# Local attention: the mask matmuls move from before the score matmuls to behind them

## The chip, the cores and the metric

The kernel runs on one core of a Trainium2 chip. The metric is the device time of one execution in microseconds (us); the median of three runs stands for the kernel. One further execution was recorded by the hardware profiler, and everything that is read from rows below belongs to that execution.

## The reference

The model works on one sequence of 2048 tokens with 128 channels: a recurrent block, a stack of six layers with local attention, a full attention block, and the stack of six layers once more, with the same weights. The change lies in the local attention of the two stacks, which is this, cut to what matters:

```
WINDOW = 32; HEADS = 16; DIM_HEAD = 64; DEPTH = 6
# q, k, v: (b, HEADS, n, DIM_HEAD), normalised and rotated
bk2, bv2 = look(bk), look(bv)          # each window of 32 sees itself and the one before: 64 keys
mask = (it < jb) | (it > jb + w) | (jb == -1)
sim = einsum('bhwie,bhwje->bhwij', bq, bk2) * QK_SCALE
sim = where(mask, -finfo(sim.dtype).max, sim)
attn = softmax(sim, -1)
out = einsum('bhwij,bhwje->bhwie', attn, bv2)
x = out @ Wo + x                       # then a gated feed-forward layer, added to x
```

## The kernel before

A stack works through its layers in turns. A turn takes 256 tokens in two halves of 128 tokens, j=0 and j=1; there are 8 turns to a layer, 48 to a stack, 96 in all. The order of the work is written out by hand, one program per engine: `tensor_turn` for TensorE (PE), `scalar_turn` for ScalarE (ACT), `vector_turn` for VectorE (DVE), `gpsimd_turn` for GpSimd (POOL), `sync_turn` for the queue of SyncE (SP), which issues the DMAs. They are tied together by semaphores alone (`Signal.wait` at L52), and TensorE's instructions run in the order that stands there.

In each half turn TensorE transposes probabilities (L814), projects (L767), transposes q and k (L779), attends (L829, 64 matmuls of 64 rows by 32 columns of the array), transposes q and k once more (L779), does one half of the feed-forward layer (L878 in j=0, L871 and L872 in j=1), transposes the context (L842), computes the scores of the next 128 tokens (L793 and L800), projects the context out (L850), transposes the residual (L858) and projects again (L767).

`scores` is the function that changes. Its result lies in two banks of PSUM, one for each half of the heads. First it waits for room, for q and k (`qkT_sb`), and lets its own semaphore `settled` count on. Then two mask matmuls in bf16 (L793) write a selection matrix times the masks over each bank whole (`start=True`): zero where a key is seen, -1e30 where it is not. Then 64 float32 score matmuls (L800: 8 pairs of heads, 4 windows, 2 halves) add 32 queries by 64 keys each (`start=False`). The profile shows a float32 matmul of this shape as two matmuls with a weight load each, so a block of scores is 128 matmuls there. The last one of the function counts `s_ps`, for which DVE waits (L1193: the maximum).

What masks are taken depends on the half. In j=0 the number of the mask is known when the program is built, and each mask matmul takes 64 rows of the array (64x128). In j=1 it is a register (the first group of tokens has another mask), the matmuls take all 128 rows, and two register instructions of PE's sequencer work out the address.

Behind the scores stands `project_out` (L850). It waits for the context that ACT has copied (`cT_sb`, L1063), and in j=0 ahead of it for the weights (L908: a register instruction, then a wait, then `settle`).

The DMAs that matter here are those of `copy_values` (L710, L711, L713): ten for each half turn, issued one after the other by SP as soon as `attend` has released the buffer.

Of the kernel before, what the change touches and what calls it, by code (L numbers as in the profile page):

```python
# [23 lines left out]
DH = 64  # L24
HP = H // 2
INNER = H * DH
WIN = 32
NW = P // WIN
# [456 lines left out]
def at(index):  # L485

    return slice(index, index + 1) if isinstance(index, int) else bass.ds(index, 1)


def build_window_stack(nc, nth, chain, settle, ps, xtok, ident, sel32, sel, minus_half, small, d, sem, add_phase,  # L490
# [4 lines left out]
    with ExitStack() as mem:  # L495
        def sb(name, shape, dt=F32):
            return mem.enter_context(nc.sbuf_tensor(f"f{nth}_" + name, shape, dt))
# [7 lines left out]
        masks = sb("masks", [P, 2, 512], BF16)  # L505
# [13 lines left out]
        qT = sb("qT", [P, HP, P])  # L519
        kT = [sb(f"kT{i}", [P, HP, WIN + P]) for i in range(2)]  # L520
# [94 lines left out]
    def wide_slot(use):  # L615
        b = 2 * (wide_uses.index(use) % WIDE_SLOTS)
        return ps[:, b:b + 2, :].rearrange("p b n -> p (b n)")
# [4 lines left out]
    def wait_room(pe, turn, use):  # L622

        order, uses, step = (wide, wide_uses, WIDE_SLOTS) if use in wide_uses else (narrow, narrow_uses, 2)
        i = uses.index(use)
        what, j, ahead = order[i - step]
        released[what](pe, turn + (ahead - order[i][2] - (1 if i < step else 0)), j)
# [93 lines left out]
    def tensor(pe):  # L721
# [18 lines left out]
        for u in range(2):  # L740
            transpose_qk(pe, base, 0, u)
            qkT_sb.wait(pe, base, 2 * u + 1)
        scores(pe, base, 0, 0)
        xs_sb.wait(pe, base + 1, 0)
        project(pe, base + 1, 0, "v")
# [36 lines left out]
    def scores(pe, turn, j, which):  # L782


        wait_room(pe, turn, ("s", j))
        dst = wide_slot(("s", j))
        qkT_sb.wait(pe, turn, 4 * j + 3)
        settle(pe)
        for h2 in range(2):
            rows = slice(DH * h2, DH * h2 + DH)  # L790
            if not isinstance(which, int):
                rows = slice(0, P)
            pe.matmul(dst[:, 512 * h2:512 * h2 + 512], sel[rows, :],  # L793
                      masks[rows, at(which), :].rearrange("p a n -> p (a n)"),
                      start=True, stop=False, skip_group_check=True)
        for hp in range(HP):
            for w in range(NW):
                for h2 in range(2):
                    rows = slice(DH * h2, DH * h2 + DH)
                    last = pe.matmul(dst[WIN * w:WIN * (w + 1), 512 * h2 + DH * hp:512 * h2 + DH * (hp + 1)],  # L800
                                     qT[rows, hp, WIN * w:WIN * (w + 1)],
                                     kT[j % 2][rows, hp, WIN * w:WIN * (w + 2)],
                                     start=False, stop=True, skip_group_check=True)
        last.then_inc(s_ps.sem, 1)

    def transpose_probabilities(pe, turn, j):
# [75 lines left out]
    def tensor_turn(pe, turn, step, layer, g):  # L882
        done = nth * LOADS + 1
        for j in range(GT):
# [12 lines left out]
            else:  # L897
# [3 lines left out]
                for c in range(3):  # L901
                    if c != 1:
                        wait_room(pe, turn, ("ff", c // 2))
                    grow(pe, turn, c)
            transpose_context(pe, turn, j)
            scores(pe, after, soon, 1 if j < GT - 1 else ((g + 1) % NG + (NG - 1)) // NG)
            if j == 0:
                pe.wait_ge(wo_ld, (layer + done) * 16)  # L908
# [1079 lines left out]
```

## Time and profile before

| what | value |
|---|---|
| median of three runs | 5546.33 us (5543.03 to 5546.79) |
| profiled execution | 5546.02 us |
| its span, first to last instruction | 5544.1 us |
| mean granted clock of TensorE | 0.979 of full speed |
| PE busy | 5142.9 us, 93% of the span |
| DVE, ACT, POOL busy | 78%, 72%, 45% |

The profiled execution agrees with the median within 0.3 us. Some 1.9 us of it lie outside the span. A stack is some 1.6 ms of the span, and its turns are 33.7 us apart. The busy time of PE is modelled from the start of each matmul and its size, so two starts that follow each other tell more than a duration. In the rows a time with one decimal or two is counted from the start of the span, and "[0.26 <-ACT f_cT L1063]" says that the engine sat idle for 0.26 us before and what ended it.

### The profile page before, as it was taken

Reading aid. Unit: us, or ns where it says so; the run is one execution under the profiler, and the core shown is the slowest. Engines: PE = TensorE matmul, PEld = TensorE weight load, DVE = VectorE, ACT = ScalarE, POOL = GpSimd, SP = SyncE. Lnnn points to the kernel's source line nnn. Section 1 sums busy time; section 2 is a strip of 40 time slices with the busy share of each in tenths; the row PEclk is TensorE's granted clock in tenths of the full one; section 3 lists DMA queues with packets and bytes.
Section 4 is the critical chain, followed back from the end, with each engine's and each line's share of the span. In section 5 each row is a group of like instructions: output and inputs, shape, how many; then the busy total and the mean of one; then the engine's idle time right before and its main releaser. Section 6 shows DMA issues by size and latency. Waiting matters only on the chain. (4 is left out here: it accounts for less than half of the span.)

```text
span 5544.1 us, 201581 instructions
## 1 busy us (share of the span) xinstructions
PE 5142.9 (93%) x75644; PEld 3903.1 (70%) x75644; DVE 4342.7 (78%) x6069; ACT 4001.1 (72%) x8339; POOL 2482.2 (45%) x2258
## 2 busy tenths in 40 slices
PE   4699999999999599999999999996999999999998
PEld 2477777777777377777777777775677777777776
DVE  4687887878877588888888888887787778877886
ACT  2477777777777377777777777775777777777776
POOL 0466666666666402021020210202566666666665
PEclk8899999999999799999999999998999999999999
DMA  0323232322222100000000000002222222232222
GB/s 14 82 67 78 62 80 66 80 67 74 76 71 72 31 1 3 3 2 3 1 3 1 3 3 2 1 1 54 58 75 73 73 67 76 68 79 64 76 66 74
DMA packets 192069, 256.42 MB, mean 46 GB/s; under 512 B 55586, under 2 KB 83400, under 8 KB 191560
## 3 DMA queue, kind: packets, MB, share of 16 engines
q1 hardware_dynamic: 191816, 253.30, 17.8%
q8 instruction: 127, 2.08, 0.2%
q14 instruction: 126, 1.03, 0.1%
HBM read 46.60 MB, written 1.05 MB: 9 GB/s over the span
## 5 line engine op out<-in xcount | busy, mean ns | idle before, releaser
L1327 POOL TENSOR_TENSOR f_qk<-f_prod 128x1024 f32<-128x1024 f32 x392 | 931.2, 2375 | 599.9 <-PE ps L779 563.9
L1182 DVE TENSOR_TENSOR f_prod<-ps,f_tab 128x2048 f32<-128x2048 f32 x392 | 880.1, 2286 | 396.2 <-ACT f_sq L1016 396.2
L767 PE MATMUL ps<-f_wqkv,f_xs 128*128 128x512 f32 x2372 | 1119.0, 602 | 26.2 <-ACT f_xs L996 15.6
L1827 DVE TENSOR_REDUCE b_mx<-ps 128x1 f32<-128x512 f32 x1028 | 685.3, 688 | 190.7 <-PE ps L1556 184.5
L1703 ACT ACTIVATE b_p_hi<-ps 128x512 fp32r<-128x512 f32 x1024 | 614.3, 600 | 283.0 <-PE ps L1564 271.0
L1358 POOL TENSOR_TENSOR f_qk<-f_qk,f_stat 128x1024 f32<-128x1024 f32 x392 | 738.0, 1904 | 32.9 <-POOL f_stat L1351 32.9
L1822 DVE TENSOR_TENSOR b_p_lo<-ps,b_p_hi 128x512 fp32r<-128x512 f32 x1024 | 684.5, 683 | 53.2 <-ACT b_p_hi L1703 50.5
L1564 PE MATMUL ps<-ident,b_pr 128*128 128x128 f32 x4096 | 636.8, 278 | 87.2 <-DVE b_p_lo L1822 65.0
L1720 ACT ACTIVATE b_pr<-ps,b_nm 128x512 f32<-128x512 f32 x1024 | 699.7, 689 | 0.4 <-issue 0.4
L767 PEld LDWEIGHTS ps<-f_wqkv,f_xs 128*128 128x128 f32 x2372 | 416.2, 192 | 388.7 <-issue 375.1
L1564 PEld LDWEIGHTS ps<-ident,b_pr 128*128 128x128 f32 x4096 | 471.7, 141 | 304.3 <-DVE b_p_lo L1822 256.5
L1906 POOL TENSOR_TENSOR b_both<-b_qkv 128x1024 f32<-128x1024 f32 x36 | 68.3, 1896 | 1240.8 <-ACT b_qkv L1688 1240.8
L1576 PE MATMUL ps<-b_p_hi,b_v 128*128 128x256 f32 x2048 | 568.2, 309 | 1.4
L1576 PE MATMUL ps<-b_p_lo,b_v 128*128 128x256 f32 x2048 | 511.6, 282 | 0.0
L1555 PE MATMUL ps<-b_k_hi,b_q 128*128 128x512 f32 x1028 | 475.2, 462 | 22.4 <-ACT b_pr L1720 21.3
L1016 ACT ACTIVATE f_sq<-ps 128x512 f32<-128x512 f32 x784 | 426.5, 599 | 71.4 <-PE ps L767 56.5
L1188 DVE TENSOR_REDUCE f_stat<-f_sq 128x16 f32<-128x1024 f32 x392 | 458.0, 1209 | 0.0
L779 PEld LDWEIGHTS ps<-ident,f_qk 128*128 128x128 f32 x3104 | 350.4, 142 | 140.8 <-issue 44.5
L779 PE MATMUL ps<-ident,f_qk 128*128 128x128 f32 x3104 | 416.7, 278 | 18.6 <-DVE f_prod L1182 10.5
L1044 ACT ACTIVATE f_kT<-ps 128x512 f32<-128x512 f32 x388 | 232.1, 598 | 264.5 <-PE ps L779 264.5
L850 PE MATMUL ps<-f_cT,f_wo 128*128 128x128 f32 x3072 | 388.3, 280 | 32.2 <-issue 17.6
L1050 ACT ACTIVATE f_pr<-f_pr 128x1024 f32<-128x1024 f32 x192 | 203.0, 1058 | 295.0 <-DVE f_pr L1196 295.0
(201 smaller groups left out, 10382.8 us busy)
## 6 DMA issues: line engine op xcount, KB each, us to landing
f_vbd<-f_vtok SPq DMA_DIRECT2D x1176, 128.0 KB
f_vbd<-f_vtok SPq DMA_DIRECT2D x784, 64.0 KB
f_wqkv<-in_Wqkv SPq DMA_DIRECT2D x42, 512.0 KB, 4.3
f_wo<-in_Wo SPq DMA_DIRECT2D x14, 512.0 KB, 4.0
f_w<-in_W SPq DMA_DIRECT2D x14, 341.0 KB, 3.0
f_tabs<-in_tabs SPq DMA_DIRECT2D x2, 2048.0 KB
f_w<-in_W SPq DMA_DIRECT2D x28, 64.0 KB
b_w<-in_b_Wkv SPq DMA_DIRECT2D x18, 64.0 KB, 2.0
```

The lines of the kernel that those rows point to most:

```text
L767: last = pe.matmul(dst[:, 512 * half:512 * half + 512], xs[:, j * P:(j + 1) * P], w, start=True, stop=True)
L779: last = pe.transpose(narrow_bank(use)[:, c * P:(c + 1) * P], src, ident[:])
L1182: v.tensor_tensor(prod[u][:], src.unsqueeze(2).broadcast_to([P, H, 2, DH]), tab[j % 2][:, u].unsqueeze(1).broadcast_to([P, H, 2, DH]), ALU ...
L1327: pool.tensor_tensor(qk[j % 2][u][:].rearrange("p h (s c) -> p h s c", s=2), plain, swapped, ALU.add) \
L1358: pool.tensor_tensor(dst[:], dst[:], st.unsqueeze(2).broadcast_to([P, H, DH]), ALU.mult) \
L1555: pe.matmul(ps[:, b, :], q2[:, i * P:(i + 1) * P], k_hi[:, 512 * b:512 * b + 512], start=True, stop=False)
L1564: last = pe.transpose(ps[:, PT_BANK + b % 2, k * P:(k + 1) * P], pr[i % 2][:, (KB * b + k) * P:(KB * b + k + 1) * P], ident[:])
L1576: last = pe.matmul(ps[:, C_BANK, 0:QG * P], v2[:, t, h2].rearrange("p r c -> p (r c)"), part[:, t].rearrange("p a b -> p (a b)"), start=(t ...
L1703: act.activation(p_hi[g % 2][:, KB * b:KB * b + KB, i % QG, :], ps[:, PT_BANK + b % 2, :].rearrange("p (a c) -> p a c", c=P), ACT.Copy) \
L1720: act.activation(pr[i % 2][:, 512 * b:512 * b + 512], ps[:, b, :], ACT.Exp, bias=nm[:, i % 2:i % 2 + 1], accum_out=rs[:, i // QG % 4, i % ...
L1822: v.tensor_tensor(p_lo[g % 2][where], ps[:, PT_BANK + b % 2, :].rearrange("p (a c) -> p a c", c=P), p_hi[g % 2][where].bitcast(F32), ALU.s ...
L1827: v.tensor_reduce(mx[:, i % 2, b:b + 1], ps[:, b, :], axis=AX.X, op=ALU.max).then_inc(bank_max.sem, 1)
```

## The change

The two mask matmuls of `scores` are moved behind the 64 score matmuls. The scores of the first pair of heads now open the banks (`start=(hp == 0)`, which clears what the bank holds of that quadrant), the other scores write or add without opening, and the mask matmuls add onto them and close. The last mask matmul, no longer the last score matmul, counts `s_ps`. The waits of the function and the number of its instructions stay as they are.

```
         dst = wide_slot(("s", j))
         qkT_sb.wait(pe, turn, 4 * j + 3)
         settle(pe)
+        for hp in range(HP):
+            for w in range(NW):
+                for h2 in range(2):
+                    rows = slice(DH * h2, DH * h2 + DH)
+                    pe.matmul(dst[WIN * w:WIN * (w + 1), 512 * h2 + DH * hp:512 * h2 + DH * (hp + 1)],
+                              qT[rows, hp, WIN * w:WIN * (w + 1)],
+                              kT[j % 2][rows, hp, WIN * w:WIN * (w + 2)],
+                              start=(hp == 0), stop=False, skip_group_check=True)
         for h2 in range(2):
             rows = slice(DH * h2, DH * h2 + DH)
             if not isinstance(which, int):
                 rows = slice(0, P)
-            pe.matmul(dst[:, 512 * h2:512 * h2 + 512], sel[rows, :],
-                      masks[rows, at(which), :].rearrange("p a n -> p (a n)"),
-                      start=True, stop=False, skip_group_check=True)
-        for hp in range(HP):
-            for w in range(NW):
-                for h2 in range(2):
-                    rows = slice(DH * h2, DH * h2 + DH)
-                    last = pe.matmul(dst[WIN * w:WIN * (w + 1), 512 * h2 + DH * hp:512 * h2 + DH * (hp + 1)],
-                                     qT[rows, hp, WIN * w:WIN * (w + 1)],
-                                     kT[j % 2][rows, hp, WIN * w:WIN * (w + 2)],
-                                     start=False, stop=True, skip_group_check=True)
+            last = pe.matmul(dst[:, 512 * h2:512 * h2 + 512], sel[rows, :],
+                             masks[rows, at(which), :].rearrange("p a n -> p (a n)"),
+                             start=False, stop=True, skip_group_check=True)
         last.then_inc(s_ps.sem, 1)
```

On PE, in the first half of a turn (j=0), between the transposes of the context (L842) and the output projection (L850), the order changes as follows. L793 is the masks before and the scores now; L801 is the masks now, L800 the scores before; L56 and L908 are instructions of PE's sequencer.

```order
 L842 MATMUL ps<-ident,f_cn 128x128 x4
 L56 REGISTER_ALU
-L793 MATMUL ps<-f_masks,sel 128x512 x2
-L800 MATMUL ps<-f_kT,f_qT 32x64 x64
+L793 MATMUL ps<-f_kT,f_qT 32x64 x64
+L801 MATMUL ps<-f_masks,sel 128x512 x2
 L908 ISA
 L850 MATMUL ps<-f_cT,f_wo 128x128 x8
```

The sequencer's instruction of L908, and the waits that it stands for, now come behind the masks and no longer straight behind the scores.

On PE in the second half (j=1), at the same place:

```order
 L842 MATMUL ps<-ident,f_cn 128x128 x4
-L793 ISA
-L793 REGISTER_ALU
-L793 MATMUL ps<-f_masks,sel 128x512 x2
-L800 MATMUL ps<-f_kT,f_qT 32x64 x64
+L793 MATMUL ps<-f_kT,f_qT 32x64 x64
+L801 ISA
+L801 REGISTER_ALU
+L801 MATMUL ps<-f_masks,sel 128x512 x2
 L850 MATMUL ps<-f_cT,f_wo 128x128 x8
```

Here the two register instructions for the masks' address move with the masks, from ahead of the scores to between the scores and the masks.

## Rows read from the trace of the kernel before

**Rows 1.** The page: the chain that ended last, shares of the span by engine.

```profile
PE 28%; issue 1%; ACT 1%; DVE 0%; ACTq 0%; POOL 0%; DVEq 0%; POOLq 0%
```

**Rows 2.** PE's groups: shapes xcount | busy us, mean ns | idle before, releasers.

```profile
L850 PE MATMUL ps<-f_cT,f_wo 128*128 128x128 f32 x3072 | 388.3, 280 | 32.2 <-issue 17.6 <-ACT f_cT L1063 9.4
```

**Rows 3.** PE in j=0, two moments: start us, duration us, what.

```profile
4107.50 0.27 PE L842 MATMUL ps<-ident,f_cn 128*128 128x128 f32 x1
4107.71 0.39 PE L793 MATMUL ps<-f_masks,sel 64*128 64x512 bf16 x2
4108.03 0.24 PE L800 MATMUL ps<-f_kT,f_qT 64*32 64x64 f32 x1
...
4109.59 0.22 PE L800 MATMUL ps<-f_kT,f_qT 64*32 64x64 f32 x1
4109.86 0.35 PE L850 MATMUL ps<-f_cT,f_wo 128*128 128x128 f32 x1
```

**Rows 4.** PE in j=1, the same moments.

```profile
4124.88 0.27 PE L842 MATMUL ps<-ident,f_cn 128*128 128x128 f32 x1
...
4125.51 0.24 PE L800 MATMUL ps<-f_kT,f_qT 64*32 64x64 f32 x1
...
4127.03 0.22 PE L800 MATMUL ps<-f_kT,f_qT 64*32 64x64 f32 x1
4127.51 0.46 PE L850 MATMUL ps<-f_cT,f_wo 128*128 128x128 f32 x2 [0.26 <-ACT f_cT L1063]
```

**Rows 5.** PE around one attend (L829): last or first matmul of each piece.

```profile
4102.87 0.27 PE L779 MATMUL ps<-ident,f_qk 128*128 128x128 f32 x1
4103.07 0.24 PE L829 MATMUL ps<-f_vbd,f_pT 64*32 64x64 f32 x1
...
4104.36 0.22 PE L829 MATMUL ps<-f_vbd,f_pT 64*32 64x64 f32 x1
4104.51 0.33 PE L779 MATMUL ps<-ident,f_qk 128*128 128x128 f32 x1
```

**Rows 6.** PE's sequencer in j=0: duration ns min/median/max, first and last start.

```profile
L68 PEldq EVENT_SEMAPHORE  x1: 51/51/51, 4107.0 to 4107.0; - x1
...
L908 PEldq FUSED_REGOPS  x1: 37/37/37, 4109.5 to 4109.5; - x1
```

**Rows 7.** Scores (L800) of two j=0 blocks: window, length, PE and PEld busy, clock, DMA.

```profile
222.50:224.69 2.19, 1.60 (x128) 1.44 (x128) 1.00 0.72 175
3903.00:3905.50 2.50, 1.60 (x128) 1.44 (x128) 1.00 0.73 185
```

**Rows 8.** One attend block (L829) of j=1, the same columns; the last is GB/s.

```profile
4119.00:4120.80 1.80, 1.51 (x128) 1.34 (x128) 1.00 0.59 180
```

**Rows 9.** SP's issues around the block of 4108.03 and that of 223.01.

```profile
4108.45 0.59 SPq L711 DMA_DIRECT2D f_vbd<-f_vtok  x1
4109.09 1.88 SPq L713 DMA_DIRECT2D f_vbd<-f_vtok  x3
...
223.74 0.60 SPq L710 DMA_DIRECT2D f_vbd<-f_vtok  x1
224.78 1.58 SPq L711 DMA_DIRECT2D f_vbd<-f_vtok  x1
```

**Rows 10.** The longer of the masks' two register instructions in j=1, whole run.

```profile
L793 PEldq FUSED_REGOPS  x96: 143/143/153, 238.9 to 5506.0; - x96
```

**Rows 11.** ACT's copies of the context in j=1, then its exponentials behind the scores.

```profile
4126.77 1.08 ACT L1063 ACTIVATE f_cT<-ps 128x512 f32<-128x512 f32 x2
...
4130.00 1.06 ACT L1050 ACTIVATE f_pr<-f_pr 128x1024 f32<-128x1024 f32 x1 [0.28 <-DVE f_pr L1196]
```

**Rows 12.** Where PE next needs what follows the scores: L814, then DVE's x1, then L863.

```profile
4100.37 1.04 PE L814 MATMUL ps<-ident,f_pr 128*128 128x128 f32 x8
...
4112.33 0.28 DVE L1222 TENSOR_TENSOR f_hT<-f_hT,ps 128x128 f32 x1
...
4113.66 0.38 PE L863 MATMUL ps<-ident,f_xn 128*128 128x128 f32 x2
```

## The prediction

> **What bounds the kernel now.** I read the page first: PE is busy for 93% of the span, and the chain that ended last names PE where it names anything (28%, against 1% each for ACT and for issue) [rows 1]. So a turn of the stacks costs what PE's own sequence costs, and I look there for holes. Among PE's groups the output projection L850, which follows the scores, has 32.2 us of idle time ahead of it, part of it put down to ACT's copy of the context [rows 2]. Modelled durations hide the rest, so I then went from start to start on the timeline. In the first half (j=0) the last context transpose starts at 4107.50, the masks at 4107.71, the scores at 4108.03, their last matmul at 4109.59 and L850 at 4109.86: 0.21 + 0.32 + 1.56 + 0.27 = 2.36 us [rows 3]. In the second half (j=1) it is 0.63 to the first score, 1.52, and 0.48, together 2.63 us, and there ACT's copy ended 0.26 us of idle time of PE [rows 4]. In j=0 the timeline shows no such wait.
>
> **The change, step by step, in j=0.** Nothing is added or removed; the order moves, and with it what each piece stands behind.
>
> 1. *Transposes to scores.* The trace has this passage ahead of every attend, whose matmuls have the scores' shape: last transpose 4102.87, first attend 4103.07, 0.20 us [rows 5]. The masks took 0.21 at this place.
>
> 2. *Scores to masks.* From small tiles back to a wide operation the trace has the end of attend: 4104.36 to 4104.51, 0.15 us [rows 5]. The scores' own end costs 0.27 today [rows 3]. I put the difference, 0.12, down to PE's sequencer: it comes to the instruction of L908 at 4109.5, when it has handed out the last scores, and only behind that and two waits to the weights of L850 [rows 6]. In j=0 the masks need no such instruction, so 0.15 holds for them. Bounds: 0.15 and 0.27; I take the lower, since the work in question is not theirs.
>
> 3. *Masks to L850.* The two masks run side by side and hold the array until the next piece starts, 0.32 us [rows 3]. In that time the sequencer does L908 and its waits (0.36 us from 4109.5 to 4109.86, of which some runs beside the last scores even today), so that work is now covered. If it were not, L850 would start up to 0.12 later.
>
> 4. *The scores themselves.* They last 1.56 us from first to last start, attend with as many matmuls of that shape 4103.07 to 4104.36, 1.29 [rows 3, 5]. DMA traffic as such is not the reason: another attend has 180 GB/s beside it and is as short (1.51 busy less the last matmul's 0.22) [rows 8]. What the scores have and attend has not is SP issuing DMAs meanwhile. In the block of 4108.03 SP issues 0.42 and 1.06 us after the first score. The block that starts at 223.01 lasts 1.60 - 0.22 = 1.38; there SP issues 0.73 after the first score and next at 1.77, behind the last [rows 7, 9]. I take it that an issue holds up the supply of PE's instructions for some 0.1 us (two issues, 1.56 - 1.29 = 0.27; one issue, 1.38 - 1.29 = 0.09), some time after it starts, and that it is felt only in a run of small matmuls that has used up PE's queue. SP is released by the attend before and does not move against the transposes, while the scores now start at 4107.50 + 0.20 = 4107.70 and not at 4108.03. The same two issues come 0.75 and 1.39 us after the first score: the pattern of the short blocks, the later one behind the last score. I take 1.38. Bounds: 1.29 (attend) and 1.56 (as now); the nearest row is that of 223.01.
>
> Sum for j=0: 0.20 + 1.38 + 0.15 + 0.32 = 2.05 against 2.36, 0.31 us less. Of 96 such blocks three are short already (the first of each stack [rows 7] and one more) and win only 0.13: 93 x 0.31 + 3 x 0.13 = 29.2 us. With scores of 1.29 it is 0.40 each, 38 us; with 1.56 and the 0.12 uncovered nothing (0.20 + 1.56 + 0.27 + 0.32 = 2.35).
>
> A rule of the Trainium skill stands against step 4. DMA: Bandwidth & Descriptors, section "SWDGE vs HWDGE vs iDMA", says that DMAs issued from SP have their descriptors made by dedicated hardware with no software in the loop; by that alone an issue would concern no other engine, and the scores would stay at 1.56. The trace shows blocks of 1.56 and of 1.38, though not the way from the one to the other.
>
> **The same in j=1.** Here the passage would be 0.20 + 1.52, then the masks' two register instructions, done long ahead until now and behind the scores from now on, the longer of 143 ns [rows 10]. I put them at 0.25 in place of the 0.15. Then come two masks, one after the other: they took 0.63 less the 0.11 that a transpose takes, 0.52 at most. Together 2.49. L850 may not start before 2.63, since ACT's copy of the context starts at 4126.77 at the end of a chain of its own that does not go through the scores [rows 4, 11]. So j=1 wins nothing and loses nothing; the cover is 0.14 us. If it were gone, each further 0.1 would cost 9.6 us.
>
> **What is late next.** DVE waits for the last matmul of the function. In j=0 that was the last score, which ended at 4109.81; now it is a mask that starts at 4107.50 + 0.20 + 1.38 + 0.15 = 4109.23 and takes 0.39, to 4109.62 [rows 3]: no later than before. DVE's chain then reaches x1 at 4112.61 at the latest, and L863, which needs it and stood at 4113.66, stands at 4113.35: covered by 0.7 us [rows 12]. In j=1 the masks end at most 0.2 us later than the last score did; the exponentials, which end at 4131.06, are wanted by the L814 of the next turn, 4100.37 + 33.7 = 4134.1: covered by 3 us [rows 11, 12]. The two blocks ahead of the loops I count as nothing.
>
> The profiled execution took 5546.0, 0.3 under the median: 5546 - 29 = **5517 us**.
>
> **The rivals.**
>
> *Only the sequencer's part.* The scores keep their 1.56, because what slows them goes with their own code and operands and not with SP. For it: attend differs in its operands too. Against it: blocks of the same code with 1.38 [rows 7]. Then 96 x 0.13 = 12.5, 5533.5 us.
>
> *Nothing moves: the change does not shorten what it seems to.* L908 and its waits are felt behind the masks as they were behind the scores, and the delays strike later in the block in the same number: 2.35, 5546 us. For it: most of the idle time of rows 2 is put down to no engine. Against it: PE is held by the masks for about as long as the sequencer needs.
>
> *Slower: PE reaches the scores before they are there.* Today the masks hold PE while the sequencer hands out scores behind them, and these first ones start in quick succession. With the scores in front that lead is shorter by 0.33 us. For it: the pace of the later scores is set by their supply. Against it: the sequencer's last step ahead of them is at 4107.0 [rows 6], 0.7 us before they can start. It decides from the point where the scores of j=0 last over 2.36 - 0.20 - 0.15 - 0.32 = 1.69 us. If they take all of the lost lead on top, 1.56 + 0.33 = 1.89, j=0 loses 0.20 (19 us), and j=1, with 1.52 + 0.52 = 2.04, comes to 0.20 + 2.04 + 0.25 + 0.52 = 3.01, 0.38 over its 2.63 (36 us): 5601 us. With half of it j=0 loses 0.04 and j=1 0.12: 5561 us.
>
> The Trainium skill bears on this rival: TensorE: Matmul & The Clock Gate, section "Architectural detail: the array is 16× 32×32, not 1× 128×128", gives TensorE's queue a depth of 64. By that rule a longer lead than it takes to fill the queue is worth nothing, and the rival falls if 0.7 us are enough for that. No sum changes by it.
>
> **How the numbers follow.** The forecast has 0.57 (its own range 5509 to 5526), the sequencer's part alone 0.20, no change 0.15, slower 0.08. What a measurement of this kernel can tell from no change is about 0.2%, 11 us. The forecast lies beyond it wholly, the sequencer's part with its 12.5 for two thirds; so faster 0.57 + 0.13 = 0.70, the same 0.15 + 0.07 = 0.22, slower 0.08. The range goes from 5508 (scores of 1.29 in every j=0 block) to 5546 (nothing won); it leaves out the slower case and the edges.
>
> **What the profile after would show.** Step 1: 0.20 us from the last L842 to the first score, in both halves. Step 2: 0.15 to the masks in j=0, up to 0.25 in j=1. Step 3: 0.32 from the masks to L850 in j=0. Step 4: the scores of j=0 busy for about 1.60, as in rows 7, in nearly every block. In j=1 L850 still 2.63 us behind the last transpose, with more idle time put down to ACT. A turn of 33.4 us rather than 33.7. The forecast is wrong if the scores of j=0 get no shorter, or if another engine ends a wait of PE behind L850 in j=0.

## The result and the profile after

The changed kernel takes 5521.2 us (median of four runs, 5517.3 to 5526.3), the kernel before 5546.3 in the same comparison. The ratio is 0.9955 with a 95% interval of 0.9941 to 0.9968: 25 us, or 0.45%, faster. The forecast was 5517 with a range of 5508 to 5546.

The profiled execution took 5526.3 us with a span of 5524.5, the slowest of the four, and its span is 19.6 us under that of before. The page gives its busy times and the chain that ended last:

```profile
PE 5132.4 (93%) x75644; PEld 3882.4 (70%) x75644; DVE 4339.8 (79%) x6069; ACT 4001.5 (72%) x8339; POOL 2481.6 (45%) x2258
...
PE 25%; issue 3%; ACT 2%; ACTq 0%; DVE 0%; POOL 0%; DVEq 0%; POOLq 0%
```

Against [rows 1] PE's share of the chain fell from 28% to 25%, while ACT's rose from 1% to 2% and that of issue from 1% to 3%. ACT has no more work than before (72% of the span in both); the chain merely runs through it more often, for a reason that the second half of a turn shows below.

The same moments as in [rows 3] on PE's timeline, in a block of the first half (j=0): start us, duration us, what. L793 is now the scores, L801 the masks.

```profile
4097.93 0.27 PE L842 MATMUL ps<-ident,f_cn 128*128 128x128 f32 x1
4098.13 0.24 PE L793 MATMUL ps<-f_kT,f_qT 64*32 64x64 f32 x1
...
4099.51 0.22 PE L793 MATMUL ps<-f_kT,f_qT 64*32 64x64 f32 x1
4099.66 0.39 PE L801 MATMUL ps<-f_masks,sel 64*128 64x512 bf16 x2
4099.98 0.38 PE L850 MATMUL ps<-f_cT,f_wo 128*128 128x128 f32 x1
```

0.20 to the scores, 1.38 for them, 0.15 to the masks and 0.32 to L850: 2.05 us, where [rows 3] had 2.36. SP's issues around this block:

```profile
4098.24 0.60 SPq L710 DMA_DIRECT2D f_vbd<-f_vtok  x1
4098.88 0.60 SPq L711 DMA_DIRECT2D f_vbd<-f_vtok  x1
4099.52 1.88 SPq L713 DMA_DIRECT2D f_vbd<-f_vtok  x3
```

They come 0.11, 0.75 and 1.39 us after the first score. The last two are at the places that were worked out from [rows 9]; the first was left out there (before, it came 0.22 us ahead of the first score). The third comes when the last score has started.

The second half (j=1), as in [rows 4]:

```profile
4115.03 0.27 PE L842 MATMUL ps<-ident,f_cn 128*128 128x128 f32 x1
4115.23 0.24 PE L793 MATMUL ps<-f_kT,f_qT 64*32 64x64 f32 x1
...
4116.61 0.22 PE L793 MATMUL ps<-f_kT,f_qT 64*32 64x64 f32 x1
4116.84 0.59 PE L801 MATMUL ps<-f_masks,sel 128*128 x2
...
4117.66 0.35 PE L850 MATMUL ps<-f_cT,f_wo 128*128 128x128 f32 x1 [0.23 <-ACT f_cT L1063]
```

L850 is again 2.63 us behind the last transpose, to the hundredth: PE waits for ACT's copy of the context, as before. That is why the chain goes through ACT there. In all turns together the idle time ahead of L850 that ended with this copy is 23.0 us, where [rows 2] had 9.4, and the 17.6 us put down to issue are gone:

```profile
L850 PE MATMUL ps<-f_cT,f_wo 128*128 128x128 f32 x3072 | 391.1, 280 | 23.4 <-ACT f_cT L1063 23.0
```

The first and the last start of L814, before and after (duration ns, then the two starts in us):

```profile
L814 PE MATMUL ps<-ident,f_pr x1536: 272/273/300, 214.1 to 5500.1; 128*128 128x128 f32 x192
```

```profile
L814 PE MATMUL ps<-ident,f_pr x1536: 272/273/300, 216.2 to 5479.4; 128*128 128x128 f32 x192
```

From the first turn to the last it is 5286.0 us before and 5263.2 after, 22.8 less. What lies ahead of the first of these starts took 2.1 us more in this execution, and what lies behind the last one 1.1. The 2.1 us were lost ahead of the first block of scores and masks, which is 2.5 us long in both. Between the medians of the runs the difference is 25.1 us.

### The profile page after: what moved, and what is told of

It reads as the page before. It is cut to its first block and busy times, and to the rows that moved or that the text cites. A ratio compares the mean times of both kernels' runs of the same rounds, so it can differ in the third digit from the quotient of the medians.

```text
span 5524.5 us, 201581 instructions
## 1 busy us (share of the span) xinstructions
PE 5132.4 (93%) x75644; PEld 3882.4 (70%) x75644; DVE 4339.8 (79%) x6069; ACT 4001.5 (72%) x8339; POOL 2481.6 (45%) x2258
## 3 DMA queue, kind: packets, MB, share of 16 engines
HBM read 46.60 MB, written 1.05 MB: 9 GB/s over the span
## 5 line engine op out<-in xcount | busy, mean ns | idle before, releaser
L767 PE MATMUL ps<-f_wqkv,f_xs 128*128 128x512 f32 x2372 | 1120.6, 602 | 26.2 <-ACT f_xs L996 15.6
L767 PEld LDWEIGHTS ps<-f_wqkv,f_xs 128*128 128x128 f32 x2372 | 416.8, 192 | 390.1 <-issue 376.5
L850 PEld LDWEIGHTS ps<-f_cT,f_wo 128*128 128x128 f32 x3072 | 357.4, 191 | 89.6 <-ACT f_cT L1063 74.7
L850 PE MATMUL ps<-f_cT,f_wo 128*128 128x128 f32 x3072 | 391.1, 280 | 23.4 <-ACT f_cT L1063 23.0
```

The source lines that it names most:

```text
L767: last = pe.matmul(dst[:, 512 * half:512 * half + 512], xs[:, j * P:(j + 1) * P], w, start=True, stop=True)
L850: last = pe.matmul(narrow_bank(("o", j))[:, 0:P], wo[:, hp, :], cT[:, hp, :], start=(hp == 0), stop=(hp == HP - 1))
```

## Experiments

Two theories stood against each other for the scores. A: what lengthens them is the time at which SP issues DMAs, and the change starts the scores earlier against those issues. B: it is the scores' own code or the way they write the banks. A second question was what the passage from the scores to L850 costs, and a third what holds the second half.

### SP's copies 0.32 us later, masks first

The edit to the kernel before; each `settle` is one count on SP's own semaphore.

```
-        copy_values(sp, turn + 1, 0)
+        copy_values(sp, turn + 1, 0, 5)
...
         ctx_ps.wait(sp, turn, j - 2)
         settle(sp)
+        for _ in range(pause):
+            settle(sp)
```

> The kernel before, masks first, but SP counts its settling semaphore five times more ahead of the ten copies of each j=0, which puts their issues some 0.32 us later. Theory A (the scores are held up by SP's issues, and the change wins by starting them earlier against those issues): the issues come 0.1, 0.75 and 1.4 us after the first score, as they do in the changed kernel, the scores of j=0 fall from 1.56 to 1.39 us, 93 x 0.17 = 16 us, 5530 us. Theory B (the scores are shorter because they open the banks and no longer add onto masks, or through their place in the code): the scores stay at 1.56 us, 5546 us.

Measured: 5533.4 us (5529.4 to 5536.0, nine runs) against 5546.6, ratio 0.9975 (0.9965 to 0.9985). The scores in two blocks of j=0: window, length, PE and PEld busy, clock, DMA share, GB/s. Their line is L802 here.

```profile
4102.90:4104.80 1.90, 1.63 (x128) 1.42 (x128) 1.00 0.74 199
4136.50:4138.40 1.90, 1.62 (x128) 1.46 (x128) 1.00 0.75 200
```

And the issues around the first of them, whose first score stands at 4103.16:

```profile
4103.24 0.59 SPq L712 DMA_DIRECT2D f_vbd<-f_vtok  x1
4103.87 0.60 SPq L713 DMA_DIRECT2D f_vbd<-f_vtok  x1
4104.52 1.88 SPq L715 DMA_DIRECT2D f_vbd<-f_vtok  x3
```

The block of [rows 3] in the kernel before, in the same columns:

```profile
4107.90:4109.84 1.94, 1.78 (x128) 1.56 (x128) 1.00 0.63 174
```

With the order of before and not one instruction of PE touched, the scores are down from 1.78 busy to some 1.63. Over all 96 blocks they last 1.42 us on average from first to last start, where it was 1.56; eleven blocks, all of the first stack, stayed at 1.53 to 1.58. Theory B has no place for this. One block of j=1 of this run had no issue of SP's beside it, though 195 GB/s of DMA traffic:

```profile
3919.40:3921.20 1.80, 1.54 (x128) 1.38 (x128) 1.00 0.74 195
```

Less the last matmul's 0.22 that is 1.32 us, close to attend's 1.29: with no issue beside them the scores need little more than attend, in spite of their other operands.

### The same delay, masks last

The same edit to the changed kernel.

> The changed kernel, masks last, with the same 0.32 us of delay ahead of SP's copies in j=0. Theory A: the issues come 0.43 and 1.07 us after the first score, as in the kernel before, and the scores of j=0 go back from 1.39 to some 1.55 us: 96 x 0.16 = 15 us over the changed kernel, 5536 us. Theory B: the scores stay at 1.39 us, 5521 us. In both the masks start 0.15 us behind the last score and L850 0.32 us behind the masks.

Measured: 5538.3 us (5534.6 to 5541.7, ten runs), ratio to before 0.9983 (0.9974 to 0.9993), so 17 us over the changed kernel. Two blocks of j=0, the same columns:

```profile
4102.20:4104.20 2.00, 1.77 (x128) 1.55 (x128) 1.00 0.79 203
4135.70:4137.90 2.20, 1.79 (x128) 1.57 (x128) 1.00 0.76 198
```

The issues around the first of them, whose first score (L795) stands at 4102.38:

```profile
4102.79 0.59 SPq L712 DMA_DIRECT2D f_vbd<-f_vtok  x1
4103.43 0.59 SPq L713 DMA_DIRECT2D f_vbd<-f_vtok  x1
4104.06 1.88 SPq L715 DMA_DIRECT2D f_vbd<-f_vtok  x3
```

The issues now come 0.41 and 1.05 us after the first score, as in [rows 9], and the scores of these blocks are as long as they were before the change (over all 96 they last 1.54 us on average). One delay, set into both orders, shortens the scores in one and lengthens them in the other: the order of masks and scores is not what sets their length.

The starts of the single matmuls show the same thing without any edit. In the trace of the kernel before, the 194 blocks of scores have 307 pauses of 45 ns or more between two starts (those in the first 34 matmuls of a block left out). All but 3 have an issue of SP's ahead of them, and eight in ten begin 0.21 to 0.29 us after one started, although issues come some 0.64 us apart. The 192 attends of that trace, which have no issue beside them, have 4 such pauses. In the changed kernel 185 of 187 such pauses follow the issue 0.75 us after the first score, and none the one at 0.11.

### The weights' wait ahead of the scores, masks first

The edit to the kernel before; the three lines stood behind `scores`.

```
+            if j == 0:
+                pe.wait_ge(wo_ld, (layer + done) * 16)
+                settle(pe)
             transpose_context(pe, turn, j)
...
-            if j == 0:
-                pe.wait_ge(wo_ld, (layer + done) * 16)
-                settle(pe)
             project_out(pe, turn, j)
```

> The kernel before, with the wait for the output projection's weights (L908: a register instruction, a wait and a settle) moved from behind the scores of j=0 to ahead of the context's transposes. Theory A (behind the scores PE's sequencer is late with L850 because of these instructions): from the last score to L850 0.15 to 0.17 us in place of 0.27, 96 x 0.11 = 10.6 us, 5535.5 us; the scores stay at 1.56 us. Theory B (0.27 us is what L850's own weight load costs behind small tiles): 0.27 us and 5546 us.

Measured: 5537.1 us (5535.6 to 5542.1, ten runs), ratio 0.9983 (0.9974 to 0.9993). The end of a block of j=0:

```profile
4103.04 0.21 PE L800 MATMUL ps<-f_kT,f_qT 64*32 64x64 f32 x1
4103.18 0.38 PE L850 MATMUL ps<-f_cT,f_wo 128*128 128x128 f32 x1
```

0.14 us in place of the 0.27 of [rows 3]; over all 96 blocks it is 0.146 against 0.269. Theory A holds: the passage itself costs 0.15, and the other 0.12 was PE's sequencer with L908 and its wait. But of 96 x 0.123 = 11.8 us the run gained 9.5. The first matmul of L850 is longer (0.38 against 0.35), and the second starts 0.213 us behind it where it was 0.184: 96 x 0.029 = 2.8 us go back there. The changed kernel shows the same 0.38 in j=0, above.

Added to the 13.2 us that the delay of SP's copies gained, that is 22.7 us of the 25.1 that the change is worth, without the change. The two were run apart; no run has both.

### ACT's table load behind the copies of the context

The edit to the changed kernel, in `scalar_turn`:

```
-                act.preload_act_table_set("natural_log_exp_and_others")
             store_context(act, turn, j)
             if j == 1:
+                act.preload_act_table_set("natural_log_exp_and_others")
                 shift_into_projection(act, turn + 2, (g + 2) % NG)
```

> The changed kernel, with ACT's table load at the end of the feed-forward (1.28 us in j=1) moved behind the copies of the context. Theory A (in j=1 nothing but ACT's copy of the context holds L850): the block of j=1 from the last context transpose to L850 falls from 2.63 to 0.20 + 1.38 + 0.21 + 0.21 + 0.35 = 2.35 us, 96 x 0.28 = 27 us, 5494 us. Theory B (another wait stands right behind that copy, or the time comes back later in the turn because ACT has the same work to do): 5510 to 5521 us, with PE idle ahead of another line of j=1 or of the next j=0.

Measured: 5509.7 us (5503.6 to 5510.8, four runs), ratio to before 0.9931 (0.9914 to 0.9948). The end of a block of j=1 on PE's timeline:

```profile
4106.75 0.38 PE L801 MATMUL ps<-f_masks,sel 128*128 x1 [0.21 <-issue]
4106.96 1.95 PE L850 MATMUL ps<-f_cT,f_wo 128*128 128x128 f32 x16
4108.74 0.38 PE L858 MATMUL ps<-ident,f_xf 128*128 128x128 f32 x2
4109.45 1.12 PE L767 MATMUL ps<-f_wqkv,f_xs 128*128 128x512 f32 x2 [0.33 <-issue]
```

and ACT beside it:

```profile
4105.21 1.08 ACT L1063 ACTIVATE f_cT<-ps 128x512 f32<-128x512 f32 x2
4106.30 1.28 ACT L1105 ACT_TABLE_LOAD   x1
4107.60 0.29 ACT L991 ACTIVATE f_xs<-f_xs,f_carried 64x1 f32<-64x1 f32 x1
4108.08 0.42 ACT L995 ACTIVATE f_xs<-f_hT 64x256 f32 x1 [0.19 <-ACT f_xs L991]
4108.51 0.42 ACT L996 ACTIVATE f_xs<-f_hT 64x256 f32 x1
```

The block of j=1 fell from 2.63 to 2.23 us, further than was expected, since L850 starts 0.21 us behind the last mask and not 0.35: masks of 128 rows and L850 use the array in the same shape, and L850 comes as soon behind the last mask as that mask behind the first. (One record of the pair of masks is missing here.) But a turn fell from 33.46 to 33.32 us alone. Theory B: from L858 to L767 it is now 0.71 us here, 0.67 on average where it was 0.34, since L767 needs what L996 writes, and that has stayed behind the table load; the next run shows that this is the reason.

### The table load behind that shift as well

The load now stands behind `shift_into_projection` and ahead of `guess_norms`, the first that needs it. In the changed kernel:

> The changed kernel with ACT's table load of j=1 moved further, behind the copies of the context and behind the shift into the projection (L991 to L996). With the copies alone ahead of it the block of j=1 fell to 2.23 us, but PE then waited 0.34 us longer ahead of L767 for that shift. Theory A (the shift was the next wait and the last one): the passage from L858 to L767 in j=1 goes back from 0.67 to 0.34 us, 96 x 0.34 = 32 us, 5478 us, a turn of 33.0 us. Theory B (a third wait, such as the exponentials or the guesses behind the table load): 5490 to 5510 us, with PE idle at another line.

Measured: 5455.2 us (5454.2 to 5456.3, four runs), ratio to before 0.9833 (0.9817 to 0.985), 66 us under the changed kernel. PE's waits over the turns of the second stack (us in total, times, longest) have one line left:

```profile
PE ps L801 <- issue: 9.8, 46, 0.2
```

The line stands where one record of a pair of masks is missing, as in the block above. L850's row among PE's groups, with no idle time ahead of it where [rows 2] had 32.2 us:

```profile
L850 PE MATMUL ps<-f_cT,f_wo 128*128 128x128 f32 x3072 | 383.8, 278 | 0.0
```

The passage from L858 to L767 in j=1:

```profile
4109.97 0.38 PE L858 MATMUL ps<-ident,f_xf 128*128 128x128 f32 x2
4110.19 4.46 PE L767 MATMUL ps<-f_wqkv,f_xs 128*128 128x512 f32 x10
```

The turn is 32.77 us. Theory A, and 23 us more than it expected: that passage fell to 0.22 and not to 0.34 only, as L767 had waited there a little even before, and L767's matmuls behind it took 0.10 less.

The same move of the load in the kernel before, masks first:

> The kernel before with the same move of ACT's table load. Then j=1 too is set by PE's own sequence, and the two orders of masks and scores can be compared in both halves. Theory A: the block of j=1 becomes 0.11 + 0.22 + 0.31 + 1.50 + 0.15 = 2.29 us in place of 2.63 (with 0.27 at the end 2.41), and with the changed order it is 2.23; 5546 - 96 x 0.34 = 5513 us (with 0.27 5525), so that the change is worth some 30 to 35 us here. Theory B (masks last only pay in j=0 through SP's issues): the same distance of 25 us to the run with masks last.

Measured: 5494.4 us (5492.8 to 5497.3, four runs), ratio 0.9903 (0.9887 to 0.992). A block of j=1:

```profile
4129.34 0.27 PE L842 MATMUL ps<-ident,f_cn 128*128 128x128 f32 x1
...
4131.48 0.22 PE L800 MATMUL ps<-f_kT,f_qT 64*32 64x64 f32 x1
4131.62 0.38 PE L850 MATMUL ps<-f_cT,f_wo 128*128 128x128 f32 x1
```

The block of j=1 is 2.30 us on average, as expected with 0.15 at its end (there L908 does not stand in the way). The time is better than the 5513 that were expected, for the same 0.12 and 0.10 us behind L858. With j=1 set by PE in both kernels, masks last is worth 5494.4 - 5455.2 = 39 us in place of 25. In j=0 that is the same 0.27 us as ever, in j=1 0.07 up to L850 and 0.10 within it; 96 x 0.44 = 42 us by these means, against 39 between the medians.

### Two more DMAs during attend

Two DMAs from SP in each turn of the changed kernel, issued while PE runs the attend of j=0, 64 bytes each; then the same with 128 KB each.

```
     def sync_turn(sp, turn, layer, g):
+        extra(sp, turn, layer * NG + g)
...
+    def extra(sp, turn, step):
+        qkT_ps.wait(sp, turn, 5)
+        settle(sp)
+        sp.wait_ge(probed, step * 32 + 1)
+        settle(sp)
+        for i in range(2):
+            sp.dma_start(scratch[DH * i:DH * i + 1, 0:16], vecs_src[DH * i:DH * i + 1, 0:16]).then_inc(probed, 16)
```

> The changed kernel with two more DMAs from SP in each turn, issued while PE runs the attend of j=0, which has none beside it otherwise. Each moves 64 bytes from one tile of SBUF to a scratch tile. Theory A (the issue itself holds up PE's supply, whatever it moves): attend in j=0 goes from 1.29 to 1.38 to 1.56 us. Theory B (descriptors or bytes do it): 1.29 us as now.

> The same two additional DMAs with 128 KB each, 64 partitions of 2 KB, as the copies of the values have. Theory A (the issue itself): attend in j=0 as long as with the small ones, 1.38 to 1.56 us. Theory B (descriptors or bytes): 1.38 to 1.56 us here and 1.29 with the small ones. If both stay at 1.29 us, what slows the scores is something else that goes with the time of SP's copies.

Measured: 5539.9 and 5539.2 us, in one run each. An attend of j=0 and one of j=1 (L841), which has no issue beside it, with the small DMAs:

```profile
4098.30:4100.20 1.90, 1.56 (x128) 1.40 (x128) 1.00 0.01 0
4114.30:4116.10 1.80, 1.51 (x128) 1.35 (x128) 1.00 0.59 137
```

and with the large ones:

```profile
4100.30:4102.20 1.90, 1.57 (x128) 1.41 (x128) 1.00 0.17 40
4116.20:4118.00 1.80, 1.51 (x128) 1.35 (x128) 1.00 0.59 134
```

Over 96 turns the attend of j=0 lasts 1.36 us in both (median), 1.29 without. 64 bytes do what 128 KB do, at 0 GB/s, and 137 GB/s without an issue do nothing: it is the issue. The 0.07 us are a little under the smallest that was expected. Of the issues, 0.33 and 0.9 us after attend's first matmul, I can't say how much each did.

Much of the rest of the time lost in these runs stands in the scores: the additional DMAs shift SP's copies as well, and the scores last 1.51 us with the small ones (copies 0.31 and 0.94 us after the first score) and 1.45 with the large ones (0.24 and 0.87). With attend's 0.07 that is 96 x 0.19 = 18 us and 96 x 0.13 = 12 us; the two runs lie 19 and 18 us over the changed kernel's median, whose own executions lie up to 9 us apart.

One thing stays open. Two small DMAs 0.33 and 0.9 us into attend cost 0.07 us; two of SP's copies at about the same places in the scores of the same run bring them to 1.51 us, 0.19 more than the 1.32 of the block that had none. The copies come in a row of ten, with traffic beside them, and the two small ones alone. Which of these makes the difference was not tested, so the issue is shown as a cause, but not its price in the scores.

## Why the prediction came out

*Transposes to scores: right.* 0.20 us in both halves.

*Scores to masks: right.* 0.15 in j=0. In j=1 0.21 on average with the register instructions in between (0.25 was allowed). That the 0.27 of the kernel before is made of 0.15 and the sequencer's 0.12 was shown by the wait set ahead.

*Masks to L850: the term was too small.* The 0.32 to its first matmul was right, but the sum ended there. L850's second matmul starts 0.213 us behind the first where it was 0.184. In both traces it starts some 0.215 us behind L850's first weight load; the first matmul now starts with that load (both at 4099.98) and no longer 0.03 us behind it (4109.83 and 4109.86), so its earlier start brings nothing. This is 0.03 us in each j=0, 2.8 us in all, and the larger part of the distance between 29 and 25 us. The run with the wait set ahead shows the same 0.213 with masks first.

*The scores in j=0: right in size and in what moves them.* 1.39 us on average (1.38 was forecast), and SP's two issues stand where they were placed. The delay by 0.32 us moved the effect out of the one kernel and into the other. The price of some 0.1 us for each issue was too simple. The count left out an issue just ahead of the scores or 0.1 us into them, which costs nothing that shows; the one 0.42 or 0.75 us into them and the one at 1.06 do cost, and two in attend cost 0.07 together. The forecast did not rest on that price, as it took its 1.38 from a whole block with its issues at nearly the same places. The Trainium skill's DMA: Bandwidth & Descriptors, section "SWDGE vs HWDGE vs iDMA", has dedicated hardware make the descriptors of such DMAs. No run here looked at how they are made, but the conclusion that was weighed from it, that an issue concerns no other engine, falls with these runs. By what way SP's issue reaches PE's supply of instructions is open; no run here looked at that either.

*j=1: right in the result, its term for PE too long.* It is 2.63 us, with ACT's copy as the cause. But with that wait gone PE comes to L850 after 2.23 us and not after 2.49, so the cover was 0.40 and not 0.14. The scores were taken at 1.52 as before, although they move against SP's issues in j=1 as well: these come 0.10, 0.73 and 1.38 us after the first score where it was 0.30 and 0.94, and the scores last 1.38. The two masks hold the array for 0.43 us and not 0.52, and the register instructions cost 0.21 and not 0.25. ACT's wait hid all of this, and the sum did not feel it.

*The sum.* 0.31 less 0.03 for L850 and 0.01 for the scores is 0.27 us for j=0, and turns of 33.46 in place of 33.73 us: 96 x 0.27 - 3 x 0.17 = 25.4 us, against 25.1 between the medians. That these agree so closely is partly chance, since from the first to the last L814 the two profiled executions differ by 22.8.

*The rivals.* The sequencer's part alone would have been 12.5 us; the run with that part alone gave 9.5, and in the changed kernel the scores did change. That nothing moves fell with it. The slower case, that PE comes to the scores too early, did not occur: they lasted 1.39 us, far from its point of 1.69.

## What to carry to other kernels

A run of 128 small matmuls took 1.29 to 1.56 us here, and what stood behind it decided whether the sequencer's work was felt: put long instructions behind such a stretch, so that waits and register work are done under them, as L908 is under the masks (0.12 us less in each j=0). Look then at what other queues do at that time; shifting a burst of issues by a third of a microsecond was worth half of this change. And where one half of a loop has slack, an improvement in it is worth nothing until the wait that makes the slack is gone: with ACT's table load moved, the same change was worth 39 us and not 25.

## What had not been expected of the hardware

DMAs of 64 bytes and of 128 KB, issued by SP, cost a run of small matmuls on PE the same: 0.07 us for two issues in attend. In the scores the price goes with the place: 1.32 us with no issue beside them, 1.38 with issues 0.11 and 0.75 us after the first score, 1.56 with 0.42 and 1.06. DMA traffic at 137 to 180 GB/s without issues costs attend nothing (1.51 busy with it and without).

From the last mask of 128 rows to L850, two uses of the array of the same shape, it is 0.21 us, as between the two masks; from masks of 64 rows, which run side by side, to L850 it is 0.32 us. By these figures the shared shape was worth some 0.1 us in j=1 once L850 was free to start.

ACT's copies of the context ran straight behind the Gelus, with no table load between them (the copies start at 4105.21, the load follows them at 4106.30), so a load that had stood ahead of them could go behind.
